# Four-batch FFN on one core: a reciprocal root with a Newton step for the carried norm, a third slice bank, output scalings placed later, and another order in batch 0

### What does this kernel compute?

```python
c = x @ W.T + ((x @ A_b.T) @ B_b.T) * s_b          # adapter b of the batch
amp = sigmoid(c @ amp_w + amp_b)
ph = tanh(c @ ph_w + ph_b) * pi
h = (cos(ph) + sin(ph)) * amp
for l in range(2):
    ent = (h @ ent_w[l] + ent_b[l]) @ ent_pw[l] + ent_pb[l]
    h = layer_norm(h + ent, ln3_g[l], ln3_b[l])
    t = h @ path_w[l][p] + path_b[l][p]             # p = 0, 1
    h = layer_norm(h + sum_p t * (cos(phase[l][p]) + sin(phase[l][p])), ln4_g[l], ln4_b[l])
out = x + h
```

### What was edited?

The carried root: ScalarE now gives r = 1/sqrt(S) in place of sqrt(S), and VectorE makes S*r, S*r*r and (S*r*r - 3)*(S*r), which is -2*sqrt(S) after one Newton step; the factor in the bias columns changes its sign to match. Before, VectorE made sqrt(S) + S/sqrt(S) with a reciprocal. The slices use banks 0, 1 and 2 in turn, and a slice waits for the gate two slices ahead of it where it waited for the last one. `gain_out` of tiles 2 and 3 comes behind the first two feature tiles of the next batch, and GpSimd adds tiles 0 and 1 ahead of the scale chain for tiles 2 and 3. In batch 0 the weight tiles, the bias rows and their ones-matmuls stand in another order.

```diff
--- before.py
+++ after.py
@@ -305,13 +305,17 @@
                 return bank[6 + k % 2][:, :]
             return bank[ENT_BANK[st // 2] + k][:, :]
 
-        Y_BANK, S_BANK, P_BANK, NORM_BANK = KT, 0, 1, 3
+        Y_BANK, S_BANKS, NORM_BANK = KT, 3, 3
         FILL = ((0, 1), (2, 3, 4), (5, 6, 7))
         SUMS = 3 + 4 + 4
 
         def spread_bank(n):
 
             return bank[KT + n] if n < 2 else bank[NORM_BANK]
+
+        def p_bank(b):
+
+            return bank[1 if b == 0 else 2]
 
         def sums(b, st, m):
 
@@ -477,9 +481,9 @@
                 carried_scale(b)
                 token_scale(b, 0)
                 if with_next:
-                    token_scale(b, 2)
-
                     for i in range(NT):
+                        if i == 2:
+                            token_scale(b, 2)
                         pool.wait_ge(gained, b * NT + i + 1)
                         nc.gpsimd.tensor_tensor(res[:, i, :], work[:, i, :], res[:, i, :],
                                                 ALU.add).then_inc(out_done, 1)
@@ -579,7 +583,7 @@
             def gate(bb, s, place, source=None):
 
                 m = s % KT
-                source = bank[S_BANK + s % 2] if source is None else source
+                source = bank[s % S_BANKS] if source is None else source
                 act.wait_ge(s_mm, bb * NSLICE + s + 1)
                 if s < KT:
                     nc.scalar.activation(place[m], source[:, :], ACT.Tanh,
@@ -700,6 +704,7 @@
                     act.wait_ge(added, sums(b, (n - 2) // KT, (n - 2) % KT))
                 elif b:
                     act.wait_ge(added, sums(b - 1, 2, 2 + n))
+                    act.wait_ge(sq_done, b * NT)
                 nc.scalar.activation(squares[n % 2], work[:, m, :], ACT.Square).then_inc(squared, 1)
 
             def feature_tile(b, st, m):
@@ -709,7 +714,7 @@
             def norm_root(b, st):
 
                 act.wait_ge(norm_mm, b * 3 + st + 1)
-                nc.scalar.activation(tau, bank[NORM_BANK][:, :], ACT.Sqrt).then_inc(tau_root, 1)
+                nc.scalar.activation(tau, bank[NORM_BANK][:, :], ACT.Abs_reciprocal_sqrt).then_inc(tau_root, 1)
 
             def token_square(b, i):
                 n = 3 * NT + i
@@ -734,29 +739,32 @@
 
             def batch(b, with_next):
                 if b == 0:
-                    bias_rows(2)
                     act.wait_ge(llo, KT)
                 if with_next:
                     for k in range(KT):
                         x_high(b + 1, k)
                 for m in range(KT):
                     feature_tile(b, 0, m)
-                    if b == 0 and m in (1, 2):
-                        stage_tile(2, m + 1)
-                if b == 0:
-                    bias_rows(3)
+                    if b == 0 and m == 1:
+                        stage_tile(2, 2)
+                    if b == 0 and m == 2:
+                        p_high(b + 1, p_bank(b))
+                        stage_tile(2, 3)
                 if with_next:
-                    p_high(b + 1, bank[P_BANK])
-                    if b == 0:
-                        last_rows()
+                    if b:
+                        p_high(b + 1, p_bank(b))
                     for s in FILL[0]:
                         next_gate(b, s)
+                        if b == 0:
+                            bias_rows(2 + s)
                 norm_root(b, 0)
                 for m in range(KT):
                     feature_tile(b, 1, m)
                 if with_next:
                     for s in FILL[1]:
                         next_gate(b, s)
+                        if b == 0 and s == 2:
+                            last_rows()
                 norm_root(b, 1)
                 for m in range(KT):
                     feature_tile(b, 2, m)
@@ -927,7 +935,7 @@
                 st = BIAS_ORDER[n]
                 dve.wait_ge(bias_mm, n + 1)
                 nc.vector.tensor_scalar(bias_col[:, st, :], spread_bank(n)[:, 0:KT],
-                                        0.5 / math.sqrt(D) if st else 1.0, None, ALU.mult).then_inc(col_set, 1)
+                                        -0.5 / math.sqrt(D) if st else 1.0, None, ALU.mult).then_inc(col_set, 1)
 
             for k in range(FT + RING):
                 j = k - RING
@@ -1008,9 +1016,9 @@
             def norm_tau(b, st):
 
                 dve.wait_ge(tau_root, b * 2 + st + 1)
-                own.inc(nc.vector.reciprocal(tau_q, tau), dve)
-                own.inc(nc.vector.tensor_tensor(tau_q, bank[NORM_BANK][:, :], tau_q, ALU.mult), dve)
-                nc.vector.tensor_tensor(tau, tau, tau_q, ALU.add).then_inc(tau_done, 1)
+                own.inc(nc.vector.tensor_tensor(tau_q, bank[NORM_BANK][:, :], tau, ALU.mult), dve)
+                own.inc(nc.vector.tensor_tensor(tau, tau_q, tau, ALU.mult), dve)
+                nc.vector.scalar_tensor_tensor(tau, tau, -3.0, tau_q, ALU.add, ALU.mult).then_inc(tau_done, 1)
 
             def carried_sum(b):
 
@@ -1064,30 +1072,38 @@
                                                ALU.mult, ALU.add).then_inc(out_done, 1)
 
             def batch(b, with_next):
+                if with_next and b:
+                    for k in range(KT):
+                        x_low(b + 1, k)
+                for m in range(KT):
+                    feature_out(b, 0, m)
+                    if b == 0 and m == 0:
+                        for k in range(KT):
+                            x_low(b + 1, k)
+                    if m > 1:
+                        square_add(b, 0, m - 1)
+                    z_low(b, 0, m)
+                    if b and m == 1:
+                        gain_out(b - 1, 2)
+                        gain_out(b - 1, 3)
+                    if b == 0 and m == 1:
+                        stage_tile(2, 2)
+                    if b == 0 and m == 2:
+                        p_low(b + 1, p_bank(b))
+                        stage_tile(2, 3)
+                square_add(b, 0, KT - 1)
+                if with_next and b:
+                    p_low(b + 1, p_bank(b))
                 if b == 0:
                     bias_centre(2)
-                if with_next:
-                    for k in range(KT):
-                        x_low(b + 1, k)
-                if b:
-                    gain_out(b - 1, 2)
-                    gain_out(b - 1, 3)
-                for m in range(KT):
-                    feature_tile(b, 0, m)
-                    if b == 0 and m in (1, 2):
-                        stage_tile(2, m + 1)
-                square_add(b, 0, KT - 1)
-                if b == 0:
                     bias_centre(3)
-                if with_next:
-                    p_low(b + 1, bank[P_BANK])
-                if b == 0:
-                    bias_columns(3)
-                    dve.wait_ge(col_set, 3)
                 norm_tau(b, 0)
                 for m in range(KT):
                     feature_tile(b, 1, m)
                 square_add(b, 1, KT - 1)
+                if b == 0:
+                    bias_columns(3)
+                    dve.wait_ge(col_set, 3)
                 norm_tau(b, 1)
                 for m in range(KT):
                     feature_tile(b, 2, m)
@@ -1235,7 +1251,7 @@
                 if n < 2:
                     pe.wait_ge(s_act, NSLICE - 1 + n)
                 elif n == 2:
-                    pe.wait_ge(stage_done, STAGES * KT)
+                    pe.wait_ge(tau_done, 1)
                 else:
                     pe.wait_ge(row_set, 1)
                 if st == STAGES - 1:
@@ -1296,9 +1312,10 @@
                     if b:
                         pe.wait_ge(rho_in, b)
                     else:
-                        pe.wait_ge(col_set, 3)
+                        pe.wait_ge(stage_done, STAGES * KT)
                 else:
                     pe.wait_ge(tau_done, b * 2 + st)
+                    pe.wait_ge(col_set, 3)
                 if st < 2:
                     last = nc.tensor.matmul(bank[NORM_BANK][:, :], ones[:, :], sum_sq, start=True, stop=True)
                 else:
@@ -1309,10 +1326,15 @@
 
             def next_slice(b, s):
 
-                pe.wait_ge(s_act, (b + 1) * NSLICE + s - 1)
-                if b == 0 and s < 2:
+                if s >= S_BANKS:
+                    pe.wait_ge(s_act, (b + 1) * NSLICE + s - 2)
+                elif s < 2:
+                    pe.wait_ge(s_act, (b + 1) * NSLICE + s - 1)
+                if b == 0 and s < S_BANKS:
                     pe.wait_ge(stage_done, 3 * KT + 1 + s)
-                slice_product(b + 1, s, bank[S_BANK + s % 2][:, :])
+                if s == 1:
+                    pe.wait_ge(p_lo, b + 2)
+                slice_product(b + 1, s, bank[s % S_BANKS][:, :])
 
             def batch(b, with_next):
                 for st in range(STAGES):
@@ -1326,13 +1348,12 @@
                     if with_next and st < STAGES - 1:
                         if st == 0:
                             if b == 0:
-                                spread_bias(2)
```

(6 more changed lines are left out.)

### What does the profiler show before the change?

How to read it: one execution, slowest core, us unless ns; L and a number is a source line. 1 busy time by engine, 2 the same in 40 slices (tenths; PEclk the granted TensorE clock), 3 DMA queues, 4 the chain that set the end, 5 groups by cost and what they waited for, 6 DMA issues and landing times.

```text
span 474.2 us, 5239 instructions
## 1 busy us (share of the span) xinstructions
PE 433.0 (91%) x1864; PEld 344.8 (73%) x1864; DVE 308.6 (65%) x410; ACT 247.0 (52%) x404; POOL 88.4 (19%) x136
## 2 busy tenths in 40 slices
PE   8999999999999949999996999899699989987981
PEld 7888878888888728877784777688477768855661
DVE  5768785953988762837468374747636564669666
ACT  6636535868856754468334355833526574143132
POOL 3340000300215000000263300027310003740011
PEclk9999999999999979999999899999889999988996
DMA  8655775652544200000006000000300000130002
GB/s 274 237 237 148 229 229 173 205 196 87 179 154 175 93 1 0 1 0 0 24 12 231 26 0 1 0 24 37 140 1 1 0 1 0 67 112 0 0 2 88
DMA packets 12846, 40.12 MB, mean 85 GB/s; under 512 B 2322, under 2 KB 2322, under 8 KB 11796
## 3 DMA queue, kind: packets, MB, share of 16 engines
q1 hardware_dynamic: 12820, 39.78, 24.3%
HBM read 34.53 MB, written 5.24 MB: 84 GB/s over the span
## 4 chain that ended last, share of the span: by engine, by line
PE 49%; ACT 20%; DVE 20%; issue 8%; POOL 3%; DVEq 0%; POOLq 0%
PE bank L1147 23%; PE bank L1217 10%; PE bank L1285 9%; DVE fold L1011 6%; DVE work L977 4%; ACT z_h L694 4%; DVE work L971 2%; ACT h_h L694 2%; DVE work L1033 2%; ACT L588 2%; ACT L712 2%; ACT fold L703 2%; DVE fold L1013 1%; DVE fold L1012 1%; PE bank L1134 1%
## 5 line engine op out<-in xcount | busy, mean ns | idle before, releaser
L1011 DVE RECIPROCAL fold<-fold 128x512 f32<-128x512 f32 x8 | 26.8, 3353 | 53.0 <-ACT fold L712 53.0
L1217 PE MATMUL bank<-x_h,mb_h 128*128 128x512 f32 x128 | 52.1, 407 | 6.6 <-ACT amp L588 5.0
L1285 PE MATMUL bank<-h_h,stage_h 128*128 128x512 f32 x128 | 53.1, 415 | 3.0 <-DVE h_l L999 3.0
L694 ACT ACTIVATE z_h<-work 128x512 fp32r<-128x512 f32 x32 | 20.1, 628 | 64.7 <-DVE work L971 36.3
L1217 PE MATMUL bank<-x_h,mb_l 128*128 128x512 f32 x128 | 51.5, 403 | 0.0
L1217 PE MATMUL bank<-x_l,mb_h 128*128 128x512 f32 x128 | 51.5, 402 | 0.0
L1285 PE MATMUL bank<-h_l,stage_h 128*128 128x512 f32 x128 | 51.0, 398 | 0.0
L1285 PE MATMUL bank<-h_h,stage_l 128*128 128x512 f32 x128 | 51.0, 398 | 0.0
L451 POOL TENSOR_TENSOR corr<-var,newton_a 128x2 f32<-128x2 f32 (+1 forms) x11 | 4.3, 390 | 202.6 <-DVE var L1018 202.0
L1217 PEld LDWEIGHTS bank<-x_h,mb_h 128*128 128x128 f32 x128 | 24.9, 195 | 14.4 <-ACT amp L588 6.3
L999 DVE TENSOR_TENSOR z_l<-work,z_h 128x512 fp32r<-128x512 f32 x32 | 24.9, 777 | 15.9 <-ACT z_h L694 14.6
(11 more groups left out here) (187 smaller groups left out, 1086.5 us busy)
## 6 DMA issues: line engine op xcount, KB each, us to landing
raw<-in_ent SPq DMA_DIRECT2D x24, 512.0 KB, 4.7
work<-in_ent SPq DMA_DIRECT2D x8, 512.0 KB, 4.5
raw<-in_xr SPq DMA_DIRECT2D x4, 1024.0 KB, 4.8
out<-raw SPq DMA_DIRECT2D x16, 256.0 KB, 2.5
raw<-in_path SPq DMA_DIRECT2D x6, 512.0 KB, 3.8
fold<-in_ap SPq DMA_DIRECT2D x8, 256.0 KB, 5.6
amp<-in_xt SPq DMA_DIRECT2D x2, 1024.0 KB, 5.2
path_t<-in_xt SPq DMA_DIRECT2D x2, 1024.0 KB, 5.8
```

Source lines behind the costliest of these rows:

```text
L694: nc.scalar.activation(feature_h[st + 1][:, m, :], work[:, m, :], ACT.Copy).then_inc(zhi, 1)
L1011: own.inc(nc.vector.reciprocal(tau_q, tau), dve)
L1217: nc.tensor.matmul(dst, a[:, k, c], v[:, k, :], start=k == 0 and n == 0, stop=False)
L1285: last = nc.tensor.matmul(dst, a, v, start=k == 0 and p == 0, stop=k == KT - 1 and p == 2)
```

### How fast was the old version?

| | before |
|---|---|
| median of 3 runs | 474.95 us (474.07 to 476.78) |
| profiled execution, its own time | 476.06 us |
| its span | 474.2 us |
| TensorE busy | 433.0 us (91%) |
| VectorE busy | 308.6 us (65%) |
| ScalarE busy | 247.0 us (52%) |
| GpSimd busy | 88.4 us (19%) |
| mean granted TensorE clock | 0.967 |
| reciprocal on VectorE, 128x512 (line 1011) | 8 times, 3.35 us each |
| multiply on VectorE behind it (line 1012) | 0.70 us |
| a table load on ScalarE before the square root (line 712) | 1.28 us |

### What happened to the run time?

New time over old: 0.9467, so faster.

The changed kernel took 450.93 us (median of 4 runs, 448.64 to 451.5) beside 475.87 us for the kernel before on the same chip: ratio 0.9467, 95% interval 0.9416 to 0.9519. The forecast was 449 us, 443 to 458. The profiled span fell from 474.2 to 449.4 us.

What follows compares the result with a forecast made beforehand. TensorE was taken to bound the batches, so only its stalls, the clock lost behind them and the unfilled last batch could give time: 6 + 5.5 + 3 + 4.5 + 5.3 + 2 = 26.3 us, predicting 449 us, 443 to 458.

Steps and rivals of the forecast that it cites:

- the extra load each round: Reciprocal root on ScalarE: extra table loads of 1.28 us each round, part of the slower case, about 480 us, chance 0.02.
- in the middle batches the faster root buys almost nothing, since TensorE is fed there.: Middle batches: the faster root was given almost no gain there, TensorE being busy nearly throughout.
- The third bank: Slices' waits for a gate, 5.0 us in three, should go with the third bank: 4.5 us.
- Batch 0's order: Batch 0: TensorE's 7.6 us wait for stage 2's last weight tile shrinks as adapter product and slices go first: 6 us.
- The adapter product's low part: Batches 1 and 2: slice 0's 7.6 us of waits mostly covered, 5 to 6 us, plus about 3 us of clock.
- The last batch: Last batch: two norms each end 2.65 us sooner, 5.3 us; earlier start of its first tiles adds 2 us.
- The strongest way to be slower: Batch 0's new operations and in-order queues stall TensorE, and extra table loads come: about 480 us, chance 0.02 slower.
- a ring of waits in batch 0: Batch 0: ScalarE's bias rows ahead of the root, the spread behind the first root, stalling TensorE; part of about 480 us.

### Why the total was right and four of its terms were not

The main cause of the measured 24.9 us (475.87 to 450.93) is the faster root. Put alone into the kernel before it saved 15.8 us (477.28 to 461.47), and 14.0 us by the profiled spans, of which 8.3 us lie in stages 1 to 3 of batches 0 to 2 and 4.7 us in the last batch. The prediction had given it 5.3 us and had the remainder from elsewhere. That the total came out is luck: errors of both signs cancelled.

**What the root saves by itself.** On VectorE three operations of 0.69 us stand where a reciprocal of 3.35 us and two such operations stood, so the root is ready 2.66 us sooner, eight times. ScalarE still makes one table load of 1.28 us ahead of it, seven times in both kernels, so the extra load each round, which the prediction feared, did not come. One load is new, 25 in the whole kernel for 24, ahead of the square root of the last batch's own norm:

```profile
439.47 1.28 ACT L732 ACT_TABLE_LOAD   x1
440.76 0.29 ACT L732 ACTIVATE root<-sumsq,eps_sum 128x1 f32<-128x1 f32 x1
```

It stands in all six kernels with the new root, not in the two with the old one, and costs nothing: from the last batch's first square of a token tile to its last root ScalarE took 8.36 us before and 8.35 us after. The Trainium skill, "ScalarE: Activation LUTs", section "What ACT_TABLE_LOAD costs", gives 1283 ns for the load, which the trace has to the nanosecond, and about 1380 ns of drain beside it; here the root starts within 0.02 us of the load's end in six of the seven and the load within 0.02 us of the activation before (where ScalarE waits for nothing else), so no such drain is seen, and the measurement decides.

**The step that failed: "in the middle batches the faster root buys almost nothing, since TensorE is fed there."** TensorE was fed, but through ScalarE, which works in order: root, then the features that need it, with sines between them, then the gates that empty the slice banks. In the kernel before the gate of the sixth slice began only when these were done, and the eighth slice, which needs the same bank, stood 1.7 us for it; a like wait of 0.5 us lay behind stage 1 of each batch. The prediction had read only the first kind, 5.0 us; the other came to 1.6 us:

```profile
PE bank L1217 <- ACT raw L585: 1.6, 3, 0.6
```

ScalarE and TensorE of the kernel before, behind stage 2 of batch 1 (start us, us, engine, line, operation, idle before and what ended it):

```profile
303.75 0.63 ACT L694 ACTIVATE z_h<-work 128x512 fp32r<-128x512 f32 x1 [0.89 <-DVE work L977]
...
304.92 1.28 ACT L588 ACT_TABLE_LOAD   x1
306.22 1.27 ACT L588 ACTIVATE amp<-bank,col 128x512 f32<-128x512 f32 x2
```

```profile
306.96 0.50 PE L1217 MATMUL bank<-x_h,mb_h 128*128 128x512 f32 x1 [1.66 <-ACT amp L588]
```

ScalarE with the new root alone put into that kernel:

```profile
297.33 0.63 ACT L694 ACTIVATE z_h<-work 128x512 fp32r<-128x512 f32 x1 [0.90 <-DVE work L977]
...
298.50 1.28 ACT L588 ACT_TABLE_LOAD   x1
299.79 0.69 ACT L588 ACTIVATE amp<-bank,col 128x512 f32<-128x512 f32 x1
301.63 0.69 ACT L588 ACTIVATE amp<-bank,col 128x512 f32<-128x512 f32 x1 [1.15 <-PE bank L1221]
```

Stage 2 of that batch began at 287.59 us before and at 283.88 us with the root alone, so the sixth slice's gate came 15.9 us behind it where it had come 18.6 us behind, and the seventh's now waits for TensorE where TensorE had waited. With the root alone changed these waits of TensorE, 6.6 us in all, are gone, and stages 1 to 3 take 42.3 us in each of batches 0 to 2 where they took 45.0: 8.3 us in all, against the 4.5 us forecast, and forecast for another part of the change. The step failed because it looked at TensorE's share of busy time and not at the engine that ends its small waits.

**The third bank, credited with those 4.5 us, gives nothing here.** With it taken out of the changed kernel the time was 450.15 us beside 450.93, and no gate wait came back. It isn't without effect: in the changed kernel with the old root and three banks there is no gate wait in the middle batches either. So either remedy is enough, and one wait can't be saved twice. For the bank this is in part argued: it is the only other change to the slices behind stages 1 and 2, but no run had it alone in the kernel before. The two undo runs alone, +11.2 us for the root and -0.8 us for the bank, hide this; only the root in the kernel before, where both remedies are absent, shows that it ends those waits alone.

**Batch 0's order: forecast 6 us, measured 7.7 us** (458.61 us with the old order put back). The 7.6 us wait for the last weight tile was rightly read as a matter of order, since the adapter product and the slices needed less of that work. What the forecast left out is the low clock behind that wait: the ten matmuls that follow it (two for a bias row, eight of the adapter product) held TensorE for 4.6 us before and for 2.3 us in the changed kernel (1.86 + 0.46), and the granted clock from stage 0 to 1 of batch 0 was 0.89 before and 1.00 after. Against these 7.6 + 2.3 us stand new waits of 0.4 and 1.1 us and 0.7 us in small steps around the moved matmuls.

**The adapter product's low part: forecast to nearly vanish, 8.5 us with its clock; it gave 3.3 us.** The wait fell only from 3.8 to 3.4 us in each of batches 1 and 2, 0.8 us where 5 to 6 had been forecast; the other 2.5 us are clock, TensorE's busy time in stage 0 of both batches, 43.4 us before and 40.9 after. That clock is partly luck, for with the same waits of 3.4 us the two stretches took 47.8 us here, 49.0 us with two slice banks and 49.4 us with batch 0 in its old order. The step that failed was that the move hides GpSimd's delay at no cost. The additions for tiles 0 and 1, now ahead of GpSimd's scale chain, run while VectorE splits the next input, and the third feature tile waits for an addition of its own buffer that starts only then. VectorE in the changed kernel, batch 2 (start us, us, engine, line, operation, idle before and what ended it):

```profile
309.02 4.56 DVE L890 TENSOR_TENSOR x_l<-path_t,x_h 128x512 fp32r<-128x512 f32 x4
...
317.60 1.41 DVE L1041 SCALAR_TENSOR_TENSOR work<-work,rstd,fold 128x512 f32<-128x512 f32 x2
320.26 0.75 DVE L979 TENSOR_SCALAR work<-bank,bias_col 128x512 f32<-128x512 f32 x1 [1.25 <-POOL raw L488]
```

GpSimd in the same stretch:

```profile
308.40 3.43 POOL L488 TENSOR_TENSOR raw<-work,raw 128x512 f32<-128x512 f32 x2 [1.95 <-DVE work L1041]
...
318.43 2.98 POOL L488 TENSOR_TENSOR raw<-work,raw 128x512 f32<-128x512 f32 x2 [2.74 <-DVE work L1041]
```

And VectorE with GpSimd's additions cut to one column:

```profile
306.26 2.50 DVE L890 TENSOR_TENSOR x_l<-path_t,x_h 128x512 fp32r<-128x512 f32 x4
...
314.33 0.75 DVE L979 TENSOR_SCALAR work<-bank,bias_col 128x512 f32<-128x512 f32 x1 [0.15 <-POOL raw L488]
```

The same four subtractions take 4.56 us under the additions and 2.50 us without: 2.06 us, and 1.10 us of the other wait, together 3.2 of the 3.4 us that TensorE stands. With these additions cut down, that wait is gone, stage 0 of batches 1 and 2 took 19.8 us in place of 23.1 and 24.7, and the kernel 442.55 us, 8.4 us less. The old order had the same collision elsewhere: there the two scalings took 3.45 us, where they take 1.41 us alone. With the old places put back into the changed kernel it took 454.22 us, so the move is worth 3.3 us. By TensorE's waits its larger part lies in the last batch, where 1.9 us of waits for split features in stage 1 came back, against 0.8 us in batches 1 and 2.

**The last batch: forecast 5.3 + 2 = 7.3 us, measured 5.5 us.** Both forecasts were near, and a loss of clock stands beside them. With the root alone put into the kernel before, the last batch took 4.7 us less (2.2 from stage 1 to 2, 0.9 from stage 2 to 3, 1.6 from there to the end; of the 2.2 us 1.4 are clock, 0.90 before and 1.00 with the new root). The scalings' places gave 2.4 us from stage 1 to 2 (14.82 us with the old places, 12.43 with the new). Then stage 2 to 3 took 17.89 us where it took 16.31 with the root alone, and 17.17 before: 1.6 us lost, so 4.7 + 2.4 - 1.6 = 5.5. The split features of stage 2 now meet GpSimd's additions for the last residual tiles. GpSimd in the changed kernel:

```profile
403.86 6.32 POOL L479 TENSOR_TENSOR raw<-raw,fold 128x512 f32<-128x512 f32 x4 [7.45 <-DMA raw<-in_xr]
```

VectorE there:

```profile
405.95 1.39 DVE L1007 TENSOR_TENSOR h_l<-work,h_h 128x512 fp32r<-128x512 f32 x1 [0.70 <-ACT h_h L698]
407.26 0.73 DVE L985 SCALAR_TENSOR_TENSOR work<-fold,bias_col,bank 128x512 f32<-128x512 f32 x1
407.92 1.13 DVE L999 SCALAR_TENSOR_TENSOR fold<-fold 128x512 f32<-128x512 f32 x1
408.97 1.76 DVE L1007 TENSOR_TENSOR h_l<-work,h_h 128x512 fp32r<-128x512 f32 x1
```

Operations of 0.69 us took 1.39, 1.13 and 1.76 us, and TensorE waited 1.54 and 1.09 us. The matmuls behind these waits ran at a granted clock that fell to 0.81 for the stretch, and that is the whole of the shortfall: with two slice banks the same collision was there, TensorE waited 1.52 and 1.08 us, the clock was 1.00, and the stretch took 15.19 us in place of 17.89. At that clock the last batch would have given 8.2 us. With batch 0 in its old order, and the same waits, it took 16.59 us at 0.90, so what the clock does behind these waits differs from trace to trace. The collision by itself costs little: the stretch took 14.77 us with the old places and 14.75 us with the small additions, no addition of GpSimd in it and the clock at 1.00, which is 0.4 us less than 15.19, although the three operations lost 2.2 us together (1.39 + 1.13 + 1.76 - 3 x 0.69). No run moved these additions alone.

**The sum.** By stretches of the span: root in stages 1 to 3 of batches 0 to 2 8.3 us, batch 0's order 7.7, stage 0 of batches 1 and 2 3.3, last batch 5.5; together the 24.8 us by which the profiled span fell. The parts come from cutting one span into stretches, so their sum shows nothing by itself; the share of batch 0's order is 10.5 - 2.8 us, and the run with the old order confirms it. The forecast for the same four was 4.5, 6, 8.5 and 7.3, 26.3 us. Two were 3.8 and 1.7 us short and two 5.2 and 1.8 us over, which comes to 1.5. The parts don't add as single undo runs: 11.2 - 0.8 + 3.3 + 7.7 = 21.4 us, short of 24.9, since the gate waits have two remedies. The strongest way to be slower that the prediction saw, a ring of waits in batch 0 (ScalarE copies bias rows, TensorE spreads them, and both stand around the root), exists in a small form: with the old root behind the new order TensorE waited 2.3 us for a bias row and that stretch took 4.1 us more.

### What carries over to other kernels?

An engine that is fed is fed by something: follow each of its small waits back through the in-order queue of the engine that ends it, for a faster step at the head of that queue may end the wait while the wait's own line names only its tail. When two parts of a change can end the same wait, undoing each alone shows too little, so put one alone into the kernel before. And when work of GpSimd is moved off a wait, look at what VectorE does in the stretch where it lands.

### What did the runs show of the hardware?

- GpSimd's additions slow VectorE by what VectorE reads and by when it starts. While the additions ran, subtractions of two SBUF tiles took 1.39 and 1.76 us for 0.69, and the first two of `x_l`'s four took 1.66 and 1.78 us, the other two, behind the additions, 0.68; in the same stretch an operation with one input in PSUM took 0.73 us, its usual time. Operations that had begun before an addition kept their time too: `work` at 308.24 us took 0.75 us with an addition from 308.40 on. The Trainium skill, "GPSIMD Engine Reference", section "Specifications", says that the SBUF interfaces are shared with VectorE and names instructions with two SBUF inputs; this trace agrees.
- The same wait may or may not cost the clock. In the changed kernel slice 0 waited 3.4 us in batch 1 and in batch 2. The windows from the first slice to the norm's matmuls in these batches:

```profile
243.29:252.90 9.61, 6.17 (x28) 4.84 (x27) 5.54 (x8) 4.31 (x7) 1.65 (x2) 1.00 0.58 222
319.76:331.00 11.24, 7.81 (x28) 6.00 (x27) 5.53 (x8) 4.31 (x7) 3.88 (x4) 0.85 0.40 140
```

The same 28 matmuls kept TensorE busy 1.6 us longer in the second, where the granted clock fell to 0.85 (part of it at 1.2 GHz). With two banks it was batch 1 that lost the clock (25.84 us for stage 0) and batch 2 that kept it (23.14). So stretches with the same waits of TensorE differ by up to 2.7 us, for a reason that these runs do not show, and part of a single trace's account is such luck; the medians of four runs say more.
